# Two graph-attention layers: score rows from three bf16 parts, in a new order of work

**Profiler page.** How to read it: one execution, slowest core, us unless ns; L and a number is a source line. 1 busy time by engine, 2 the same in 40 slices (tenths; PEclk the granted TensorE clock), 3 DMA queues, 4 the chain that set the end, 5 groups by cost and what they waited for, 6 DMA issues and landing times.

```text
span 981.7 us, 16706 instructions
## 1 busy us (share of the span) xinstructions
PE 923.2 (94%) x5824; PEld 790.1 (80%) x5824; DVE 810.3 (83%) x2200; ACT 739.4 (75%) x1441; POOL 420.3 (43%) x319
## 2 busy tenths in 40 slices
PE   1688999999999999999999999999999999999984
PEld 1356879888897988889798888979798897999863
DVE  4659797898989889898989989898998988697953
ACT  2449797879788787978878797887878798587842
POOL 1018072534618253451815345281635528181811
PEclk9789999999999999999999999999999999999996
DMA  7011201002020200202020020202002000000001
GB/s 241 6 59 65 65 2 65 1 2 86 1 86 2 68 19 1 87 1 86 2 86 2 1 87 1 87 1 86 2 1 86 2 22 1 22 2 22 2 22 44
DMA packets 28676, 37.38 MB, mean 38 GB/s; under 512 B 944, under 2 KB 20016, under 8 KB 28592
## 3 DMA queue, kind: packets, MB, share of 16 engines
q1 hardware_dynamic: 28592, 36.31, 11.4%
HBM read 27.92 MB, written 8.39 MB: 37 GB/s over the span
## 4 chain that ended last, share of the span: by engine, by line
PE 88%; DVE 5%; ACT 3%; issue 2%; POOL 1%; DMA 1%; SPq 0%; POOLq 0%; ACTq 0%; DVEq 0%
PE bank L311 22%; PE bank L196 12%; PE bank L334 11%; PE bank L274 11%; PE bank L233 11%; PE bank L345 10%; PE bank L247 5%; PE bank L323 3%; PE bank L216 2%; PE bank L258 1%; DVE junk L876 1%; DMA hid_T<-in_L_gnn_a_dram 1%; POOL logit L497 1%; DVE logit L888 1%; DVE attn L788 1%
## 5 line engine op out<-in xcount | busy, mean ns | idle before, releaser
L497 POOL TENSOR_TENSOR logit<-logit,mask 128x1024 f32<-128x1024 f32 x160 | 339.7, 2137 | 149.0 <-ACT logit L640 149.0
L311 PEld LDWEIGHTS bank<-xl,logit 128*128 128x128 f32 x2048 | 245.3, 192 | 12.4 <-issue 6.2
L311 PE MATMUL bank<-xl,logit 128*128 128x129 f32 x2048 | 249.1, 275 | 0.9 <-ACT logit L660 0.8
L640 ACT ACTIVATE logit<-bank,xl 128x512 f32<-128x512 f32 x320 | 197.1, 702 | 42.7 <-PE bank L196 42.7
L876 DVE CUSTOM_DVE_ANT_0 junk<-bank,mask_T 128x512 bf16<-128x512 f32 x320 | 200.8, 682 | 2.1 <-PE bank L196 2.1
L888 DVE TENSOR_TENSOR logit<-logit,bank 128x1024 f32<-128x1024 f32 x160 | 191.6, 1207 | 7.2 <-PE bank L196 4.4
L233 PE MATMUL bank<-attn,xs 128*128 128x512 f32 x256 | 119.3, 610 | 21.2 <-ACT xs L603 21.2
L274 PE MATMUL bank<-w_t,x1T 128*128 128x258 f32 (+1 forms) x512 | 134.4, 386 | 0.0
L345 PE MATMUL bank<-xl,logit 128*128 128x257 f32 x512 | 124.1, 387 | 4.0 <-ACT logit L660 4.0
L334 PE MATMUL bank<-w_t,hid_T 128*128 128x259 f32 x512 | 122.5, 382 | 0.0
L345 PEld LDWEIGHTS bank<-xl,logit 128*128 128x128 f32 x512 | 95.7, 194 | 16.7 <-ACT logit L660 4.5
(11 more groups left out here) (80 smaller groups left out, 1254.0 us busy)
## 6 DMA issues: line engine op xcount, KB each, us to landing
adj_t<-in_adj_dram SPq DMA_DIRECT2D x16, 1024.0 KB, 7.0
x_t<-in_x_dram SPq DMA_DIRECT2D x16, 512.0 KB, 3.8
out_dram<-out_t SPq DMA_DIRECT2D x16, 512.0 KB, 6.0
w_t<-in_L_gnn_W_dram SPq DMA_DIRECT2D x3, 256.0 KB, 7.0
w_t<-in_L_gnn_W_dram SPq DMA_DIRECT2D x1, 512.0 KB, 7.0
hid_T<-in_L_gnn_a_dram SPq DMA_DIRECT2D x1, 256.0 KB, 6.8
hid_T<-in_L_gnn_att_src_dram SPq DMA_DIRECT2D x1, 256.0 KB, 7.6
hid_T<-in_L_gnn_att_dst_dram SPq DMA_DIRECT2D x1, 256.0 KB, 7.3
```

Of the source, the lines that this page charges most:

```text
L311: last = nc.tensor.matmul(u.bank[:, j * D1:(j + 1) * D1], logit[n][:, k, q * P:(q + 1) * P], xl1[g % 2][:, k, n * D1:(n + 1) * D1], start= ...
L497: nc.gpsimd.tensor_tensor(logit[n][:, b, :], logit[n][:, b, :], mask[g % 4][:, b, :], ALU.add).then_inc(masked_ready[layer], 1)
L640: last = nc.scalar.activation(logit[n][:, b, :], u.bank[:], ACT.Prelu, bias=a_col(g, n, b), alpha=SLOPE)
```

**Timings so far.**

| | before |
|---|---|
| median of 3 runs | 982.7 us (982.52 to 984.24) |
| the profiled execution | 983.39 us, span 981.7 us |
| mean granted TensorE clock | 0.981 |
| TensorE busy | 923.2 us (94%), 5824 matmuls |
| VectorE busy | 810.3 us (83%) |
| ScalarE busy | 739.4 us (75%) |
| GpSimd busy | 420.3 us (43%) |
| chain that ended last | TensorE 88%, VectorE 5%, ScalarE 3%, issue 2% |

**Reference program.**

```python
# L0, per graph: one head
Wh = x @ W;  s_i = Wh @ a1;  s_j = Wh @ a2
e = leaky(s_i[:, :, None] + s_j[:, None, :]);  e = where(adj > 0, e, -9e15)
x = layernorm(x + leaky(softmax(e, axis=1) @ Wh))
# L1, per graph: gat_layer twice, first with 4 heads of 128, then with one of 256
xl = x @ W;  asrc = xl . a_src;  adst = xl . a_dst
e = leaky(asrc[:, :, None, :] + adst[:, None, :, :]);  e = where(adj > 0 or self, e, -1e9)
out = softmax(e, axis=1)^T @ xl + bias        # elu between the two
x = layernorm(x + L1)
```

**Change tried.** Score columns are cut on GpSimd into three parts whose upper 16 bits are each a bf16 number and which sum to the fp32 value. One bf16 transpose per set of scores lays all parts of all columns out as rows of a small tile (96 rows for the four heads, 24 for the last layer, 48 for the c columns of four heads), ScalarE copies it to SBUF, and each score row is then four bf16 matmuls with a 0/1 selection column, which pick the three part rows and sum them. The `wa0` unit is cut and laid out once, for all graphs after the first. The s row and the last layer's c row stay as they were. The joint sums and the leaky of the c columns are made for four heads at once. The score columns of `xl2` move behind the features. The lists of calls of all engines are put in another order, with one step more in all (s and the L0 mask a step later, the second normalization a step later on ScalarE).

```diff
-    STEPS = G + 5
+    PARTS = 3
+    BATCH = 4
+    STEPS = G + 6
...
+            def part_rows_of(u, parts, n):
+                nc.tensor.transpose(u.bank[:].bitcast(BF16)[0:n, 0:P], parts, ident_b[:]).then_inc(u.full, 1)
+
+            def spread_parts(u, picks, at, step, rows, n):
+                for b in range(NB):
+                    last = nc.tensor.matmul(u.bank[:, b * P:(b + 1) * P], picks[0:n, at + b * step:at + b * step + 1].broadcast_to([n, P]), rows[0:n, :],
+                                            start=True, stop=True)
+                last.then_inc(u.full, 1)
...
-                spread(take("wa0", g), [wa0[:, t, k:k + 1] for t in range(2) for k in range(KF)])
+                spread_parts(take("wa0", g), pick_last, 0, 1, wa0_part_rows, PARTS * NB)
...
+            def ab_parts(g, layer):
+                pe.wait_ge(ab_parts_ready[layer], nth(1, g, 0))
+                part_rows_of(take("ab_parts", g, layer), upper(scores[layer][:].rearrange("p s b n -> p (s b n)")),
+                             NB * PARTS * (2 if layer else 2 * H))
+
+            def score_row(u, n, which):
+                if n == LAST:
+                    spread_parts(u, pick2, which, 2, part_rows[1], NB * PARTS * 2)
+                else:
+                    spread_parts(u, pick1, which * H + n, 2 * H, part_rows[0], NB * PARTS * 2 * H)
...
-                spread(take("a_row", g, n), [a_col(g, n, b) for b in range(NB)])
+                ring.emptied(pe, "ab_parts", g, of_head(n))
+                score_row(take("a_row", g, n), n, 0)
...
-                spread(take("b_row", g, n), [b_col(g, n, b) for b in range(NB)])
+                ring.emptied(pe, "ab_parts", g, of_head(n))
+                score_row(take("b_row", g, n), n, 1)
...
+            def c_parts(g, k):
+                pe.wait_ge(c_parts_ready, batches(g, k))
+                part_rows_of(take("c_parts", g, k), upper(shift[k][:].rearrange("p s n b -> p (s n b)")),
+                             PARTS * NB * BATCH)
...
-                spread(take("c_row", g, n), [shift[:, n, b:b + 1] for b in range(NB)])
+                if n == LAST:
+                    pe.wait_ge(shift_ready[1], nth(1, g, 0))
+                    spread(take("c_row", g, n), [shift[LAST_BATCH][:, 0, 0, b:b + 1] for b in range(NB)])
+                    return
+                k = batch_of(n)
+                ring.emptied(pe, "c_parts", g, k)
+                spread_parts(take("c_row", g, n), pick_c, n % BATCH * NB, 1, c_part_rows[k], PARTS * NB * BATCH)
...
+            def cut_parts(of, parts, ready):
+                if of is not None:
+                    nc.gpsimd.tensor_copy(parts[0], of).then_inc(first_cut, 1)
+                    cuts[0] += 1
+                of = parts[0] if of is None else of
+                nc.gpsimd.tensor_tensor(parts[1], of, upper(of), ALU.subtract).then_inc(first_cut, 1)
+                cuts[0] += 1
+                pool.wait_ge(first_cut, cuts[0])
+                nc.gpsimd.tensor_tensor(parts[2], parts[1], upper(parts[1]), ALU.subtract).then_inc(ready, 1)
...
+            def ab_parts_out(g, layer):
+                u = ring.full_for(act, "ab_parts", g, layer)
+                n = NB * PARTS * (2 if layer else 2 * H)
+                nc.scalar.copy(part_rows[layer][0:n, :], u.bank[:].bitcast(BF16)[0:n, 0:P]).then_inc(u.free, 1)
...
...
-                head(t - 3, 2, 1)
-                xl1_half(t - 2, 2, 0)
-                head(t - 3, 3, 0)
-                product2(t - 4, 0)
-                head(t - 3, 3, 1)
+                head(t - 3, 2, 1)
+                ab_parts(t - 2, 0)
+                c_row(t - 4, LAST)
+                head(t - 3, 3, 0)
+                a_row(t - 2, 0)
+                b_row(t - 2, 0)
+                head(t - 3, 3, 1)
+                a_row(t - 2, 1)
+                mask_rows(t, 0)
+                a_row(t - 2, 2)
+                gather0(t - 1, 0)
+                mask_rows(t, 1)
+                b_row(t - 2, 1)
                 gather0(t - 1, 1)
```

More of the change, by code:

```diff
@@ L88, in build @@
         w2_t = sb("w2_t", [P, KH, W2])
-        wa0 = sb("wa0", [P, 2, KF])
+        wa0 = sb("wa0", [P, PARTS, 2, KF])
+        pick1 = sb("pick1", [P, NB * 2 * H], BF16)
+        pick2 = sb("pick2", [P, NB * 2], BF16)
+        pick_c = sb("pick_c", [P, BATCH * NB], BF16)
+        pick_last = sb("pick_last", [P, NB], BF16)
+        wa0_part_rows = sb("wa0_part_rows", [P, P], BF16)
+        part_rows = [sb(f"part_rows{i}", [P, P], BF16) for i in (1, 2)]
+        c_part_rows = [sb(f"c_part_rows{i}", [P, P], BF16) for i in range(LAST_BATCH)]
         minus_half = sb("minus_half", [P, NB])
@@ L118, in build @@
         joint = sb("joint", [P, H + 1, NB])
-        shift = sb("shift", [P, H + 1, NB])
+        shift = [sb(f"c_shift{i}", [P, PARTS, BATCH, NB]) for i in range(LAST_BATCH)] + [sb("last_shift", [P, 1, 1, NB])]
+        scores = [sb(f"scores{i}", [P, PARTS, NB, n]) for i, n in ((1, 2 * H), (2, 2))]
         logit = [sb(f"logit{n}", [P, NB, N]) for n in range(H + 1)]
@@ L163, in build @@
                                                           sem("nmr2_ready"), sem("out_ready"))
-        POOL_CONSTS, THROUGH = 11, 2 * KF * H + 2 * KH
+        first_cut = sem("first_cut")
+        wa0_parts_ready, ab_parts_ready, c_parts_ready = (sem("wa0_parts_ready"),
+                                                          [sem(f"ab_parts_ready{i}") for i in (1, 2)],
+                                                          sem("c_parts_ready"))
+        POOL_CONSTS, THROUGH = 20, 2 * KF * H + 2 * KH
+        cuts = [0]
         def of_head(n):
@@ L172, in whole, with batch_of, heads_of, batches @@
             return nth(1, g, 0) if n == LAST else nth(H, g, n)
-        def a_col(g, n, b):
[L175 to L181, removed]
+        def batch_of(n):
+            return LAST_BATCH if n == LAST else n // BATCH
+        def heads_of(k):
+            return slice(LAST, LAST + 1) if k == LAST_BATCH else slice(BATCH * k, BATCH * (k + 1))
+        def batches(g, k):
+            return nth(1, g, 0) if k == LAST_BATCH else nth(LAST_BATCH, g, k)
+        def a_col(g, n, b):
+            return xl2[:, b, F1:F1 + 1] if n == LAST else xl1[g % 2][:, b, AB + n:AB + n + 1]
+        def b_cols(g, k):
+            cols = xl2[:, :, F1 + 1:F1 + 2] if k == LAST_BATCH else xl1[g % 2][:, :, AB + H:AB + 2 * H][:, :, heads_of(k)]
+            return cols.rearrange("p b n -> p n b")
+        def upper(t):
+            if len(t.shape) == 3:
+                return t.bitcast(BF16).rearrange("p b (c two) -> p b c two", two=2)[:, :, :, 1]
+            return t.bitcast(BF16).rearrange("p (c two) -> p c two", two=2)[:, :, 1]
         block = ctx.enter_context(nc.Block())
@@ L204, in wa0_rows @@
                     pe.wait_ge(wa0_ready, 2 * KF)
-                spread(take("wa0", g), [wa0[:, t, k:k + 1] for t in range(2) for k in range(KF)])
+                    spread(take("wa0", g), [wa0[:, 0, t, k:k + 1] for t in range(2) for k in range(KF)])
+                    pe.wait_ge(wa0_parts_ready, PARTS - 1)
+                    part_rows_of(take("wa0_parts"), upper(wa0[:].rearrange("p s t k -> p (s t k)")), PARTS * 2 * KF)
+                    return
+                if g == 1:
+                    ring.emptied(pe, "wa0_parts")
+                spread_parts(take("wa0", g), pick_last, 0, 1, wa0_part_rows, PARTS * NB)
             def mask_rows(g, i):
@@ L354, in step @@
-                hid_rows(t - 4, 1)
-                xl1_half(t - 3, 3, 1)
-                product2(t - 5, 2)
[L357 to L362, removed]
+                a_row(t - 3, 3)
+                hid_rows(t - 4, 0)
+                product2(t - 5, 0)
+                b_row(t - 3, 2)
+                s_row(t - 1)
+                hid_rows(t - 4, 1)
@@ L363, in step @@
+                hidden0(t - 2, 0)
+                product2(t - 5, 1)
+                hid_rows(t - 4, 2)
+                hidden0(t - 2, 1)
+                hid_rows(t - 4, 3)
+                product2(t - 5, 2)
+                c_parts(t - 3, 0)
+                xl2_block(t - 4, 0)
+                c_row(t - 3, 0)
                 product2(t - 5, 3)
[L364 to L367, removed]
                 xl2_block(t - 4, 1)
-                gather0(t - 1, 0)
@@ L370, in step @@
-                c_row(t - 3, 0)
+                c_row(t - 3, 1)
+                b_row(t - 3, 3)
                 xl2_block(t - 4, 2)
                 x1_rows(t - 2, 0)
-                a_row(t - 3, 3)
                 xl2_block(t - 4, 3)
-                b_row(t - 3, 3)
                 x1_rows(t - 2, 1)
+                head(t - 3, 0, 0)
+                xl1_half(t - 2, 0, 0)
+                wa0_rows(t)
+                c_row(t - 3, 2)
+                xl1_half(t - 2, 0, 1)
+                head(t - 3, 0, 1)
@@ L377, in step @@
+                xl1_half(t - 2, 1, 0)
+                ab_parts(t - 4, 1)
+                c_row(t - 3, 3)
+                xl1_half(t - 2, 1, 1)
```

(216 more changed lines are left out.)

67 lines of the change are left out of this document (19 added, 48 removed).

**After the run.** Slower: a run takes 1.3% more time than it did.

The changed kernel takes 995.2 us (median, 994.55 to 997.77) against 983.14 us: the ratio is 1.0126, 95% interval 1.0106 to 1.0147. Forecast were 940 us and a faster kernel; it became 12 us slower. The profiled execution took 997.77 us, the longest of the four, with a span of 996.0 us; its mean granted TensorE clock was 0.965, that of the other three 0.980, and of the kernel before 0.981. So the traces differ by 14.4 us, the medians by 12.1.

A forecast was written before the change was run, and what follows sets the result against it. The prediction took TensorE to bound the steady part: 982.7 us, less 48 for the parts, plus 3 for new waits and 2 for a longer start, gave 939.7, say 940 us, range 932 to 955.

The forecast's parts named there:

- 48 us for the parts: Steady graphs: 3.2 us removed, 0.17 us of bf16 transposes added on TensorE; net 3.0 us a graph, 48 us for 16 graphs.
- 5 us for everything else: Whole run, given back: 3 us of new waits and 2 us of longer start.
- TensorE sets the pace of the steady part: Steady part: TensorE busy all 57.00 us of a 57 us stretch, VectorE 50.4, ScalarE 46.1, GpSimd 26.2.
- Fifteen rows save 3.2 us a graph: Score rows on TensorE: four bf16 matmuls at 0.225 us replace four fp32 transposes at 0.44, fifteen times a graph.
- The longer start costs 2 us: Start of the run: six constant steps on GpSimd, parts of wa0 and shifted stages add 2 us.
- New waits cost 0.2 us a graph: Steady graphs: VectorE's 50.4 us must fit into 54, so waits appear, 0.2 us a graph, 3 us in all.
- GpSimd's copy: Cutting of scores: three passes over tiny tiles on GpSimd, near 0.2 us each, which has room for them.
- The strongest way to the other side: Every graph: longer chain uncovered or VectorE stalling eight banks, over 3 us of waits, longer fill; near 988 us; slower 0.05.

**Why the prediction was wrong.**

The main cause: the new order of work costs 30 us without the new arithmetic, and that is more than the new arithmetic, as it was written, saves. With the new order and the old fp32 rows the kernel took 1013.17 us, 3.03% more than the kernel before (2.87 to 3.18%). The parts, as written, bring 18 us back (1013.17 to 995.20), which leaves 1.26% more time than before (1.06 to 1.47%). The forecast had 48 us for the parts and 5 us for everything else, so it missed by 30 us on the one side and by 25 on the other. "The new order" is here all that is not parts: the lists of calls, the sums and the leaky of the c columns made for four heads at once, and the score columns behind the features; no run separates them. The three steps, each against the kernel before it in the row:

| kernel | us | step |
|---|---|---|
| before | 983.6 | |
| new order, fp32 rows | 1013.2 | +29.6 |
| new order, parts in matmuls and transposes of over 64 rows and columns | 977.6 | -35.6 |
| the change as written (48, 24 and 12 rows, 48 and 24 columns) | 995.2 | +17.6 |

(The first three ran side by side; the last had its own runs of before, 983.14 us, so its step is good to about a microsecond.)

- *TensorE sets the pace of the steady part.* Right: busy 57.00 of 57 us before and 56.55 after. But VectorE is close behind. With the new order and fp32 rows the chain goes over it for 13 us of each graph, with the padded parts for 11 to 15 us. TensorE works through most of that; what it loses is 1.3 us a graph in the first of these kernels and near 0.3 us with padded rows.
- *Fifteen rows save 3.2 us a graph.* The price of a full-sized group was right: four bf16 matmuls take 0.23 us where four fp32 transposes took 0.44. It was read from mask transposes with 128 rows, and applied to matmuls with 48, 24 and 12. **This term was mis-sized.** Such a group takes 0.33 us, and the next fp32 product nearly 0.2 us more (1.09 instead of 0.91), so a lone group costs 0.5 us, more than the 0.44 it replaces. Padding with zeros to 128 rows took the kernel from 995.2 to 980.7 us, padding the two narrow transposes to 96 columns took it to 977.6. Between full-sized neighbours the groups with 96 rows never had the cost on entry. A smaller term was missing altogether: with full rows too, the fp32 product behind a bf16 group takes some 0.05 us more (0.95 instead of 0.91), as behind the bf16 mask transposes of the kernel before. The Trainium skill says under "TensorEngine Tiling (Array Packing)", section Tiling Modes, that 64 and 32 rows or columns are tilings of their own and that changing the mode drains TensorE. The trace agrees in where the cost appears (48, 24 and 12 rows, 24 and 48 columns, not 96); that such a drain is what it consists of, no run here shows.
- *The longer start costs 2 us.* **This term failed.** It was charged to constant steps, the cutting of `wa0` and the shifted stages. Graph 0 reaches the last product at 186.9 instead of 166.7 us; with the new order and fp32 rows at 183.6, with parts and padded rows at 182.5. So 17 us of it come from the order, and the cutting adds nothing that shows. TensorE waits 11.5 us longer in the first 150 us: 14 us more for the mask and 14 us more for a layer norm that nothing overlaps, against 21 us less for the scaled features `xs`. In the profiled execution its clock then averages 0.74 and 0.77 between 60 and 100 us, where it was at its full 2.4 GHz before; over whole runs the clock was nearly as before (0.980 against 0.981 in the other three executions), so it is not the cause. That the displaced gather is what opens the gap is read from the traces; no run moved it back alone.
- *New waits cost 0.2 us a graph.* **Too small, and taken for the wrong reason.** The order was taken as neutral, good for hiding the longer chain. With fp32 rows it makes each graph 58.1 us instead of 56.9, with no more work on TensorE. In the change as written the wait for the cut scores of the four heads alone is 8.1 us over the run, 0.5 us a graph. It stands behind GpSimd's copy, which was priced at near 0.2 us by a row with 4 elements per partition and takes 1.14 us with 32.
- *The strongest way to the other side: the order leaves a chain uncovered or VectorE stalls the banks, with the longer fill, 988 us.* It was given 5 chances in 100. The time came near it (995.2 us), but in part by another way: the longer fill is there, the steady waits of over 3 us a graph are not (the one for the scores is 0.5 us, and no other comes in every graph), and the small matmuls, which fill their place, were in neither sum. That the two numbers lie close is luck.
- *Was the new order a mistake, then?* Not shown. With ten of the fifteen rows from parts in the old order, the scores' longer way (GpSimd, TensorE, ScalarE) stalled TensorE in every graph: 1119.7 us, and 1056.5 us with the worst stall mended. The parts need an order that covers their way; the one they got covers it, at the price of a slower start and a chain over VectorE.

**What to carry to other kernels.**

When TensorE is the bottleneck, price a small matmul by a row of the same shape, rows and columns both, and look at the instruction after it: groups of 48 or fewer rows in full-sized work cost 0.1 us going in and nearly 0.2 us coming out, and zero padding, at no cost of its own, won back all but the 0.05 us that a change from bf16 to fp32 takes. A change that comes with a new order of work is two changes: count the order as a term of its own, first from the start (what does each engine of the first graphs wait for, with nothing else in flight), then from the engine that is next in line, here VectorE with 50 of 57 us. And a longer way between producer and consumer is not covered because the other engines have idle time; it is covered only if work stands at that place in every list it passes.

**What the hardware showed that was not expected.**

- Four bf16 selection matmuls with 96 or 128 rows: 0.23 us. With 48: 0.33 us, and the product behind them nearly 0.2 us longer (1.09 instead of 0.91, and 1.93 instead of 1.74). Between a group of 12 and one of 48 rows the cost comes again (two groups 0.65 instead of 0.45 us), and so it does between one of 48 and one of 96 rows (0.66).
- An fp32 product right behind bf16 work of full size: 0.95 instead of 0.91 us, in the kernel with padded rows and in the kernel before alike.
- GpSimd's copy of 128 x 32 strided fp32 took 1.14 us (1.02 on average over 16 of them), the subtraction of the same size right after it 0.20 to 0.24 us, and the copy of 128 x 8 0.19 us. In the chain of a steady graph it stands with its full 1.14 us, and TensorE idles 0.46 us behind it.
